# Quadrant products for the query features and the fold, reciprocals expanded for four head pairs at once, and the last output group in three parts

### What does this kernel compute?

```python
def _feature_map(x, rf):
    proj = einsum('bhnd,fd->bhnf', x, rf) / sqrt(64)
    return exp(proj - norm(x, axis=-1, keepdims=True))

h = layernorm(x)
q, k, v = split(einsum('bnh,oh->bno', h, w_qkv))            # 16 heads of 64
q_prime, k_prime = _feature_map(q, rf), _feature_map(k, rf)
kv = einsum('bhnf,bhnd->bhfd', k_prime, v)
normalizer = einsum('bhnf,bhf->bhn', q_prime, k_prime.sum(axis=2))
out = einsum('bhnf,bhfd->bhnd', q_prime, kv) / (normalizer[..., None] + 1e-6)
x = x + out @ w_out.T + b_out
x = x + relu(layernorm(x) @ W1 + b1) @ W2 + b2
```

### What does the change do?

The features of the queries and the fold, which were products of a block-diagonal 128x128 weight, become four products of 64x64 weights for two pairs of heads, one in each quadrant of the array; the odd pair's two heads change places in the features, and the tables follow. The two features then go to K0 and K1 at every other step. A fold step makes half of the output columns for two pairs. In slices 2 to 4 the reciprocals are expanded at steps 5 and 7, for four pairs at once, into B0, B1, K0 and K1; VectorE normalises K0 and K1 first. The last output group of the feed-forward part is made in parts of 512, 256 and 256 columns, each added and stored by itself.

```diff
+        FOUR = [B0, B1, K0, K1]
+        LAST = ((0, 512), (512, 768), (768, 1024))
+        LAST_BANKS = [D0, D1, A0]
...
             def query_features(c, p):
                 n = 8 * c + p
-                t.wait_ge(S["act_q"], n + 1)
-                if n >= 2:
-                    t.wait_ge(S["act_qt"], n - 1)
+                t.wait_ge(S["act_q"], n + 2)
+                if n > 0:
+                    t.wait_ge(S["act_qt"], n)
                 else:
                     t.wait_ge(S["dve_kpre"], 4 * NC1)
-                t.matmul(PROJ[p % 2], rf2b[:], blk(q_c, p), start=True,
-                         stop=True).then_inc(S["pe_qp"], 1)
+                if c >= 1 and p == 6:
+                    t.wait_ge(S["dve_qn"], 8 * (c - 1) + 2)
+                elif c >= 2 and p == 0:
+                    t.wait_ge(S["dve_qn"], 8 * (c - 2) + 6)
+                for k in range(2):
+                    for a in range(2):
+                        rows = slice(64 * a, 64 * a + 64)
+                        to = slice(64 * (a ^ k), 64 * (a ^ k) + 64)
+                        i = t.matmul(PROJ[k][to, :], rf2b[rows, rows], blk(q_c, p + k)[rows, :],
+                                     start=True, stop=True)
+                i.then_inc(S["pe_qp"], 2)
...
-            def fold(p):
+            def fold(n):
+                p, r = n - n % 2, n % 2
...
-                for r in range(2):
-                    i = t.matmul(EXP[r], kvb[:, p * 128:(p + 1) * 128],
-                                 wob[:, p * D + r * 512:p * D + (r + 1) * 512], start=True, stop=True)
+                for k in range(2):
+                    for a in range(2):
+                        rows = slice(64 * a, 64 * a + 64)
+                        to = slice(64 * (a ^ k), 64 * (a ^ k) + 64)
+                        c0 = (p + k) * 128 + 64 * (a ^ k)
+                        i = t.matmul(EXP[k][to, :], kvb[rows, c0:c0 + 64],
+                                     wob[rows, (p + k) * D + r * 512:(p + k) * D + (r + 1) * 512],
+                                     start=True, stop=True)
...
+            def expand_four(c, h):
+                if c == 0 and h == 0:
+                    t.wait_ge(S["d_expf"], 16)
+                    t.wait_ge(S["dve_m"], 8)
+                else:
+                    t.wait_ge(S["dve_qn"], 8 * c + 4 * h)
+                t.wait_ge(S["act_rr"], c + 1)
+                t.wait_ge(S["act_qt"], 8 * (c + 1) + 6 + 2 * h)
+                for g in range(4):
+                    p, rows = 4 * h + g, slice(32 * g, 32 * g + 32)
+                    t.matmul(FOUR[g], expfb[rows, p * 128:(p + 1) * 128], rRb[c % 2][rows, :],
+                             start=True, stop=True).then_inc(S["pe_ex"], 1)
...
+                    if n == 63:
+                        for k, (c0, c1) in enumerate(LAST):
+                            for icg in range(8):
+                                m = mm(LAST_BANKS[k][:, 0:c1 - c0], W2g[icg // 4][...],
+                                       h_sb[:, icg * 1024 + c0:icg * 1024 + c1], icg, 8)
+                            m.then_inc(S["pe_last"], 1)
+                        continue
...
-                    if 1 <= s <= 4:
+                    if 1 <= s <= 4 and j % 2 == 0:
                         query_features(s - 1, j)
...
-                    if 2 <= s <= 4 and j >= 4:
-                        expand(s - 2, 2 * (j - 4))
-                        expand(s - 2, 2 * (j - 4) + 1)
+                    if 2 <= s <= 4 and j in (5, 7):
+                        expand_four(s - 2, (j - 5) // 2)
...
-                    if 2 <= sl <= 4 and j >= 4:
-                        normalise(sl - 2, 2 * (j - 4))
-                        normalise(sl - 2, 2 * (j - 4) + 1)
+                    if 2 <= sl <= 4 and j in (5, 7):
+                        for g in (2, 3, 0, 1):
+                            normalise(sl - 2, 2 * (j - 5) + g, FOUR[g])
```

More of the change, by code:

```diff
@@ L27 @@
 PE_SEMS = ("pe_sum", "pe_ssq", "pe_k", "pe_v", "pe_nk", "pe_kp", "pe_kv", "pe_ks", "pe_q", "pe_nq",
-           "pe_qp", "pe_den", "pe_ex", "pe_m", "pe_out", "pe_l2s", "pe_l2q", "pe_f1", "pe_f2")
+           "pe_qp", "pe_den", "pe_ex", "pe_m", "pe_out", "pe_l2s", "pe_l2q", "pe_f1", "pe_f2", "pe_last")
 ACT_SEMS = ("act_mean", "act_m0", "act_lnv", "act_rstd", "act_k", "act_v", "act_nk", "act_nk2", "act_kp",
@@ L50, in build_nc @@
     w2 = nc.dram_tensor("w2", [NG * 128, 4096], F32, kind="ExternalInput").ap()
-    rf2 = nc.dram_tensor("rf2", [128, 128], F32, kind="ExternalInput").ap()
+    rf2 = nc.dram_tensor("rf2", [128, 256], F32, kind="ExternalInput").ap()
     obk = nc.dram_tensor("obk", [128, 128], F32, kind="ExternalInput").ap()
     expf_h = nc.dram_tensor("expf", [128, 1024], F32, kind="ExternalInput").ap()
-    obq_h = nc.dram_tensor("obq", [128, 64], F32, kind="ExternalInput").ap()
+    obq_h = nc.dram_tensor("obq", [128, 128], F32, kind="ExternalInput").ap()
     bout_h = nc.dram_tensor("bout", [128, 8], F32, kind="ExternalInput").ap()
@@ L75, in build_nc @@
         b2s = sbuf("b2_sb", [128, 8], F32)
-        rf2b = sbuf("rf2_bf", [128, 128], BF16)
+        rf2b = sbuf("rf2_bf", [128, 256], BF16)
         obkb = sbuf("obk_bf", [128, 128], BF16)
@@ L80, in build_nc @@
         expfb = sbuf("expf_bf", [128, 1024], BF16)
-        obqb = sbuf("obq_bf", [128, 64], BF16)
+        obqb = sbuf("obq_bf", [128, 128], BF16)
         kvs = sbuf("KV_sb", [128, 1024], F32)
@@ L272, in key_features @@
                                  k_c[:, p * C1 + s4 * 128:p * C1 + (s4 + 1) * 128],
-                                 rf2b[:], start=True, stop=True)
+                                 rf2b[:, 128 * (p % 2):128 * (p % 2) + 128], start=True, stop=True)
                 i.then_inc(S["pe_kp"], 1)
@@ L317, in query_norms @@
                     a, g = divmod(j, 4)
-                    i = mm(D0[32 * g:32 * g + 32, :], obqb[:, 32 * a:32 * a + 32], blk(sqb, j), a, 2)
+                    o = 64 * (j % 2) + 32 * a
+                    i = mm(D0[32 * g:32 * g + 32, :], obqb[:, o:o + 32], blk(sqb, j), a, 2)
                 i.then_inc(S["pe_nq"], 1)
@@ L322, in query_features @@
                 n = 8 * c + p
-                t.wait_ge(S["act_q"], n + 1)
-                if n >= 2:
-                    t.wait_ge(S["act_qt"], n - 1)
+                t.wait_ge(S["act_q"], n + 2)
+                if n > 0:
+                    t.wait_ge(S["act_qt"], n)
                 else:
                     t.wait_ge(S["dve_kpre"], 4 * NC1)
-                t.matmul(PROJ[p % 2], rf2b[:], blk(q_c, p), start=True,
-                         stop=True).then_inc(S["pe_qp"], 1)
-            def fold(p):
-                if p == 0:
-                    t.wait_ge(S["act_kvb"], 2)
+                if c >= 1 and p == 6:
[11 more added lines that the diff above has]
+                p, r = n - n % 2, n % 2
+                if n == 0:
+                    t.wait_ge(S["act_kvb"], 4)
                     t.wait_ge(S["d_wo"], 16)
                 else:
-                    t.wait_ge(S["dve_m"], p)
-                for r in range(2):
-                    i = t.matmul(EXP[r], kvb[:, p * 128:(p + 1) * 128],
-                                 wob[:, p * D + r * 512:p * D + (r + 1) * 512], start=True, stop=True)
+                    t.wait_ge(S["dve_m"], n)
+                for k in range(2):
[6 more added lines that the diff above has]
+                                     start=True, stop=True)
                 i.then_inc(S["pe_m"], 1)
@@ L354, in denom @@
                 i.then_inc(S["pe_den"], 1)
+            def expand_four(c, h):
[10 more added lines that the diff above has]
+                             start=True, stop=True).then_inc(S["pe_ex"], 1)
             def expand(c, p):
-                n = 8 * c + p
-                if n == 0:
-                    t.wait_ge(S["d_expf"], 16)
                 if p == 0:
                     t.wait_ge(S["act_rr"], c + 1)
[L363 to L366, removed]
+                t.wait_ge(S["dve_qn"], 8 * c + max(p - 1, 0))
                 rows = slice(32 * (p % 4), 32 * (p % 4) + 32)
@@ L382, in out_group @@
                     t.wait_ge(S["act_qt"], 32)
+                    t.wait_ge(S["dve_qn"], 24)
                 else:
@@ L448, in ffn_down @@
                         t.wait_ge(S["dve_o"], n - 1 - 48)
+                    if n == 63:
+                        for k, (c0, c1) in enumerate(LAST):
+                            for icg in range(8):
+                                m = mm(LAST_BANKS[k][:, 0:c1 - c0], W2g[icg // 4][:, (icg % 4) * 1024 + j * 128:
+                                                                   (icg % 4) * 1024 + (j + 1) * 128],
+                                       h_sb[:, icg * 1024 + c0:icg * 1024 + c1], icg, 8)
+                            m.then_inc(S["pe_last"], 1)
+                        continue
                     for icg in range(8):
@@ L663, in act_prog @@
                 for j in range(8):
-                    if 1 <= sl <= 4:
```

(78 more changed lines are left out.)

### Where does the old version spend its time?

One profiled execution on the slowest core, in us unless ns is written; L12 is line 12 of the kernel. 1 busy time (PEld: TensorE's weight loads), 2 busy tenths in 40 slices (PEclk: granted clock), 3 DMA queues, 4 the chain that ended last, 5 costly groups with the idle time before them and its releaser, 6 DMA issues.

```text
span 760.5 us, 9892 instructions; the slowest of 8 cores (758.8 to 760.5 us)
## 1 busy us (share of the span) xinstructions
PE 746.4 (98%) x3884; PEld 343.1 (45%) x3884; DVE 265.9 (35%) x324; ACT 212.5 (28%) x297; POOL 18.8 (2%) x39
## 2 busy tenths in 40 slices
PE   7999999999999999999999999999999999999996
PEld 2445555554444444444444444444444444444443
DVE  4373644235566898433103103103013013023023
ACT  2342535345666433330120120220220210310310
POOL 4000000000000000000000000000000000000000
PEclk9999999999999999999999999999999999999999
DMA  8996003382300333300042600060700240615024
GB/s 125 169 172 109 1 1 112 56 207 71 112 1 1 56 56 56 56 1 1 0 74 38 101 10 1 5 97 10 111 0 1 33 79 7 106 55 166 1 84 138
DMA packets 8396, 47.13 MB, mean 62 GB/s; under 512 B 1696, under 2 KB 1696, under 8 KB 4896
## 3 DMA queue, kind: packets, MB, share of 16 engines
q0 software_dynamic: 5040, 29.71, 24.9%
q1 hardware_dynamic: 3312, 16.80, 7.1%
HBM read 67.82 MB, written 8.39 MB: 100 GB/s over the span
## 4 chain that ended last, share of the span: by engine, by line
PE 92%; DMA 4%; DVE 1%; POOL 1%; issue 1%; ACT 0%; DVEq 0%; ACTq 0%; POOLq 0%
PE PA L174 31%; PE PB L174 22%; PE PD L174 19%; PE PC L174 17%; DMA xst<-xs 4%; PE PC L328 1%; PE PB L368 1%; PE PC L271 1%; DVE M_bf L796 0%; PE PB L339 0%; POOL xst L990 0%; POOL wk_bf L990 0%; ACT q_c L573 0%; DVE u L721 0%; DVE ostg L982 0%
## 5 line engine op out<-in xcount | busy, mean ns | idle before, releaser
L174 PE MATMUL PB<-u,qt_sb 128*128 128x512 bf16 x512 | 115.7, 379 | 0.0
L174 PE MATMUL PC<-wq_bf,qt_sb 128*128 128x512 bf16 x512 | 115.7, 379 | 0.0
L174 PE MATMUL PD<-wq_bf,qt_sb 128*128 128x512 bf16 x512 | 115.7, 379 | 0.0
L174 PE MATMUL PA<-u,qt_sb 128*128 128x512 bf16 x512 | 115.7, 379 | 0.0
L708 ACT ACTIVATE wq_bf<-PB,b_sb 128x1024 bf16<-128x1024 f32 x32 | 35.6, 1114 | 265.9 <-PE PB L174 265.9
L977 DVE TENSOR_TENSOR x_sb<-x_sb,PC 128x1024 f32<-128x1024 f32 x24 | 29.3, 1221 | 199.3 <-PE PC L174 199.3
L174 PEld LDWEIGHTS PB<-u,qt_sb 128*128 128x128 bf16 x512 | 50.2, 98 | 60.3
L174 PEld LDWEIGHTS PA<-u,qt_sb 128*128 128x128 bf16 x512 | 50.2, 98 | 60.3
L174 PEld LDWEIGHTS PC<-wq_bf,qt_sb 128*128 128x128 bf16 x512 | 50.0, 98 | 60.5
L174 PEld LDWEIGHTS PD<-wq_bf,qt_sb 128*128 128x128 bf16 x512 | 50.0, 98 | 60.5
L174 PE MATMUL PA<-u,wq_bf 128*128 128x512 bf16 x256 | 59.8, 379 | 0.0
(11 more groups left out here) (103 smaller groups left out, 522.0 us busy)
## 6 DMA issues: line engine op xcount, KB each, us to landing
qt_sb<-w POOLq DMA_DIRECT2D x16, 1024.0 KB, 10.0
x_sb<-xs SPq DMA_DIRECT2D x4, 2048.0 KB, 9.7
outT<-ostg SPq DMA_DIRECT2D x16, 512.0 KB, 3.8
xst<-xs POOLq DMA_DIRECT2D x3, 1024.0 KB, 32.2
wk_bf<-wk POOLq DMA_DIRECT2D x4, 512.0 KB, 16.6
wv_bf<-wv POOLq DMA_DIRECT2D x2, 1024.0 KB, 32.4
wq_bf<-wq POOLq DMA_DIRECT2D x1, 2048.0 KB, 44.0
woutT_bf<-wout POOLq DMA_DIRECT2D x1, 2048.0 KB, 15.8
```

What stands on the lines that cost most here:

```text
L174: return t.matmul(out, lhsT, rhs, start=k == 0, stop=k == n - 1)
```

### How fast was the old version?

| what | before |
| --- | --- |
| time, median of 3 runs | 762.39 us (761.89 to 762.62) |
| the profiled execution | 762.38 us, span 760.5 us on its slowest core |
| cores | 758.8 to 760.5 us, granted clock 0.997 to 1.000 |
| TensorE, VectorE, ScalarE busy | 746.4 us (98%), 265.9 us (35%), 212.5 us (28%) |
| chain that ended last | PE 92%, DMA 4%, DVE 1%, POOL 1%, issue 1% |
| 32 products of the denominators, each of 32 output columns of the array | 2.5 us busy, 384 ns mean of one |

### What did the forecast say?

It took TensorE, busy for 98% of the span, to bound the kernel in the slices; 7.5 us of gains against 10.7 us of waits made it 3.2 us slower, shaded to 2.4 us: 764.8 us, range 758.5 to 768.5 us.

### Faster or slower?

Run time went up by 1.2%.

The changed kernel took 771.81 us (median of 4 runs, 770.75 to 772.67) against 762.5 us before (median of 4 runs): a ratio of 1.0121, with a 95% interval of 1.0109 to 1.0133. It is slower by about 9.3 us.

What follows compares the result with a forecast made beforehand.

Steps and rivals of the forecast that it cites:

- The wait: At steps 6 and slice starts, features behind the four-pair expansion wait for K0 and K1: five times 2.1 us, 10.7 us.
- the loss was only the time of standing still: For the features behind the four-pair expansion, the prediction counted a loss of 10.7 us of TensorE waiting and nothing more.
- the unshaded sum of 3.2 us: Whole kernel: 7.5 us of gains against 10.7 us of waits, net 3.2 us slower.
- The shading from 3.2 to 2.4 us: Whole kernel: the net loss of 3.2 us was lowered to 2.4 us for the forecast of 764.8 us.
- The gains, 7.5 us in the forecast: Features 2.4 us, folds 0.8 us, expansions 2.4 us and the end 1.9 us, summed to 7.5 us saved.
- Features: Query features in quadrants: two pairs cost little more than one, saving 16 times 0.15 us, 2.4 us.
- Fold: Eight folds in quadrants save as much each, but their wait for the copy before grows, so 0.8 us.
- Expansion: Slices 2 to 4: twelve pairs at 0.51 us become six fours of about 0.6 us, saving 2.4 us.
- The end: Last addition shrinks from 1.28 to about 0.45 us, its transfer carries a quarter of the bytes: 1.9 us together.
- The way to the other side: Stalls near 1.2 us as VectorE normalises sooner, full savings in features and folds: 758.5 us; chance of faster 0.25.

### Why was the prediction right on the wait and wrong on the size?

**The main cause.** The change is 9.3 us slower because TensorE stands still five times for 11.0 us in all, until VectorE has emptied the two banks that the expansion of four pairs at once shares with the query features, and then works for a while at half its clock, for 4.25 us more; about 6 us of gains stand against that. Both parts are shown: with the expansion moved one step earlier, and nothing else, the kernel took 759.8 us, 12.0 us less; with the waits left in place but filled with useless products it took 767.56 us, 4.25 us less.

**The wait was foreseen and sized rightly.** The prediction said that the query features of every other step stand right behind that expansion in TensorE's program, and wait there until VectorE, behind a copy on ScalarE and a square of its own, has done the two normalisations that free their banks, five times 2.1 us, 10.7 us. The trace after has five waits of up to 2.3 us, 11.0 us. The chain could be read before the change, since its links had rows: 2.53 us, with 0.15 us for the signal, came out at 2.67 us. The expansion covers 0.39 us of it and not 0.55 us.

**The step that failed: the loss was only the time of standing still.** The prediction summed 10.7 us of waits and no cost behind them. TensorE's granted clock, 1.00 in every slice before, fell to 0.50 (1.2 GHz) after some of the waits. Products then started half as often, and the two groups after the features took 5.59 us in place of 3.91 us, 1.68 us for each fall. The profiled core had two falls, 3.4 us; the other cores had one to three, and the median of the slowest cores lost 4.25 us. The Trainium skill, "TensorE: Matmul & The Clock Gate", section "HAM oscillation — how this bites in real kernels", describes this pattern: waits between bursts of products let the clock drop, so that the next burst starts cold. The trace shows that pattern, with 0.50 in the stretch after a wait of 2.28 us, though the waits in the Trainium skill's example are longer. But the same wait, ending at 221.50 us, was followed by none, so the fall was not certain after each: on all cores it came after 18 of 40 waits. What decided between them is not shown. With 4.25 us added to the unshaded sum of 3.2 us, the forecast would have been 762.4 + 7.5 = 769.9 us; the other 1.9 us are gains that were smaller and waits that were longer by 0.3 us. The shading from 3.2 to 2.4 us had no row behind it and went the wrong way.

**The gains, 7.5 us in the forecast, came out at about 6 us, with their parts sized wrongly both ways.**

- Features: the prediction saved 0.15 us for each of 16 pairs, 2.4 us. They gained about nothing: two features and two full groups of eight products took 3.89 us before and 3.90 us after. The four products do run together (0.41 us for four), and the next group starts 0.35 us after them, against 2 times 0.22 us before. But the full group ahead of them now takes 1.83 us until they start, where it took 1.73 us until a feature of full size. The Trainium skill, "TensorEngine Tiling (Array Packing)", section "Key Properties", says that tiles work independently but that a change of tiling mode drains the array. The trace fits this: features that follow a fold, so quadrants behind quadrants, start 0.24 us after it, and 0.10 to 0.12 us more pass at each change between quadrants and full products. Whether that is the drain, or the weights, which are loaded 0.21 us ahead of a group where the shape stays and 0.01 us ahead where it changes, no run separates.
- Fold: counted at 0.8 us since it waits for its copy anyway. From the first fold to the denominators of slice 2, folds and the features of slice 1 together gained 0.74 us (25.54 us against 26.28 us). The wait at the fold stayed (0.32 us against 0.33 us), as predicted.
- Expansion: 0.4 us saved for each four in the forecast, 2.4 us. On the profiled core slices 2 to 4 take 9.9 us longer with 11.0 us of waits and 3.4 us of lower clock in them, so about 4.4 us are gained there, which the features do not explain. With the expansion one step earlier slice 4, in which no wait of TensorE is listed, takes 17.22 us against 18.12 us, 0.45 us for each four; in slices 2 and 3 pairs cost more before (0.41 to 0.51 us to the next product, against 0.32 us in slice 4), but there the saving is eaten by the new wait of 1.0 us for the exponentials, with 0.44 us of the features, and both slices take 19.17 us against 19.15 and 19.19 us before. That features and expansions together came near the forecast is luck. With the expansion by pairs put back and the rest of the change kept, the kernel took 761.71 us: pairs that follow each other without a feature between them wait for the normalisations, and these slices take 19.78 and 19.82 us.
- The end: 1.9 us counted. From the first sums of the last output slice, 305.33 us after and 295.20 us before, to the end of the last addition 460.07 us pass against 460.98 us, 0.91 us. The smaller transfer behind it gave nothing that can be relied on: 3.8 us from the last addition to the end of the span in the changed kernel, 4.8 us with the expansion one step earlier, 4.3 us before.

**The way to the other side** was named as shorter stalls of 1.2 us with 758.5 us. The stalls did not shrink by themselves, and the features gained nothing; the kernel reached 759.8 us once a group of products stood between the expansion and the features.

### What carries over to other kernels?

When several small operations are gathered into one that takes more buffers, look at what stands next in the same engine's program: if it needs one of those buffers, the whole chain of the other engines is waited for, and one step of distance can be worth more than the gathering. On TensorE a wait like these of about 2.3 us should be priced with what follows it, since the products after it may run at half clock; in a table of stretches the granted clock shows this while the busy share hides it. Packing small products into quadrants should be priced from the group before to the group after: here what the overlap saved was lost again at the two changes of shape. Removing a small operation also moves its neighbours closer together, so look for the wait that its time had been covering.

### What did the runs show of the hardware that was not expected?

- After idle waits of up to 2.28 us the granted clock fell to 0.50, but not each time: after two of five waits on the profiled core, and after 18 of 40 on all eight. Filled with eight products each, so that at most 0.45 us of idleness was left, no fall was seen after these waits on any core.
- Forty products whose results are thrown away made a kernel 4.25 us faster.
- Four 64x64 products in four quadrants took 0.41 us together, where one full product takes 0.38 us; four products of 32 rows into four banks took 0.39 us. At each change between quadrants and full products 0.10 to 0.12 us more passed than between products of one shape.
- The last transfer was not seen to get faster with its size: with a quarter of the bytes, 3.8 to 4.8 us passed from the last addition to the end of the span, against 4.3 us.
